# A two-layer attention kernel on eight cores: the last ternary subtractions on VectorE, a new stage plan, eleven f32 heads and a split last store

**Profiler page.** One profiled execution on the slowest core, in us unless ns is written; L12 is line 12 of the kernel. 1 busy time (PEld: TensorE's weight loads), 2 busy tenths in 40 slices (PEclk: granted clock), 3 DMA queues, 4 the chain that ended last, 5 costly groups with the idle time before them and its releaser, 6 DMA issues.

```text
span 86.2 us, 1979 instructions; the slowest of 8 cores (83.0 to 86.2 us)
## 1 busy us (share of the span) xinstructions
PE 73.5 (85%) x521; PEld 47.7 (55%) x521; DVE 58.6 (68%) x181; ACT 43.4 (50%) x96; POOL 31.1 (36%) x54
## 2 busy tenths in 40 slices
PE   2997489899987979999966599999999699696970
PEld 1335188577745736445522384543878387494860
DVE  3354689976638999978779417426745998986770
ACT  0601178973104988797785465694334345502510
POOL 5430699891000004999999000360000342000000
PEclk9999999999999999999999965999999999999999
DMA  0989959957992000000000000000000000001001
GB/s 3 167 261 282 320 172 242 259 139 145 289 257 65 0 0 0 11 0 0 0 0 0 0 8 0 4 0 0 0 8 0 0 0 0 4 4 61 8 0 61
DMA packets 5099, 5.96 MB, mean 69 GB/s; under 512 B 456, under 2 KB 4168, under 8 KB 5080
## 3 DMA queue, kind: packets, MB, share of 16 engines
q1 hardware_dynamic: 4800, 5.49, 24.2%
q10 hardware_dynamic: 288, 0.34, 1.8%
HBM read 3.99 MB, written 1.84 MB: 68 GB/s over the span
## 4 chain that ended last, share of the span: by engine, by line
PE 52%; DMA 13%; DVE 11%; issue 10%; SPq 7%; ACT 3%; POOL 1%; DVEq 1%; ACTq 0%; POOLq 0%
PE pv_bank L964 10%; PE score_bank L923 9%; DMA x_sb<-x 7%; PE max_bank L909 6%; DMA k_stack<-qk_parts 6%; SPq L348 4%; PE max_bank L826 3%; PE turn_max_bank L949 3%; PE max_bank L1080 2%; PE max_bank L1025 2%; PE max_bank L1009 1%; PE score_bank L1072 1%; PE score_bank L1080 1%; DVE k_masked L648 1%; PE max_bank L1010 1%
## 5 line engine op out<-in xcount | busy, mean ns | idle before, releaser
L686 DVE TENSOR_REDUCE neg_max<-max_bank 128x2 f32<-128x512 f32 x32 | 21.4, 689 | 5.6 <-PE max_bank L909 3.3
L569 ACT ACTIVATE probs<-score_bank 128x512 f32<-128x512 f32 x32 | 18.0, 597 | 7.1 <-PE score_bank L923 6.5
L923 PE MATMUL score_bank<-q_stack,k_stack 128*128 128x256 bf16 x64 | 13.9, 282 | 0.5 <-ACT fbv L542 0.5
L964 PE MATMUL pv_bank<-probs,v_hat 128*32 128x256 f32 x128 | 10.2, 397 | 0.4 <-ACT probs L569 0.4
L909 PE MATMUL max_bank<-k_stack,q_stack 128*128 128x256 bf16 x44 | 10.1, 275 | 0.4 <-DMA k_stack<-qk_parts 0.4
L908 PE MATMUL max_bank<-k_masked,q_direct 128*128 128x256 f32 x40 | 9.5, 384 | 0.4 <-DVE neg_max L686 0.4
L908 PEld LDWEIGHTS max_bank<-k_masked,q_direct 128*128 128x128 f32 x40 | 7.4, 190 | 1.8 <-issue 0.8
L923 PEld LDWEIGHTS score_bank<-q_stack,k_stack 128*128 128x128 bf16 x64 | 5.9, 101 | 3.1 <-issue 2.2
L972 PE MATMUL max_bank<-blank 128*128 128x512 bf16 x15 | 5.5, 537 | 2.2 <-DVE blank L608 1.6
L410 POOL TENSOR_TENSOR rstd_f<-var_eps_f,half_pow 128x2 f32<-128x2 f32 x2 | 1.4, 708 | 15.6 <-DVE var_eps_f L626 15.6
L909 PEld LDWEIGHTS max_bank<-k_stack,q_stack 128*128 128x128 bf16 x44 | 4.1, 97 | 4.7 <-issue 3.9
(11 more groups left out here) (228 smaller groups left out, 150.6 us busy)
## 6 DMA issues: line engine op xcount, KB each, us to landing
w_sb<-w SPq DMA_DIRECT2D x1, 904.0 KB, 9.0
qk_parts<-parts SPq DMA_DIRECT2D x4, 192.0 KB, 2.7
q_stack<-qk_parts SPq DMA_DIRECT2D x2, 384.0 KB
k_stack<-qk_parts SPq DMA_DIRECT2D x4, 192.0 KB
w_sb<-w SPq DMA_DIRECT2D x1, 512.0 KB, 6.8
qk_parts<-parts SPq DMA_DIRECT2D x4, 128.0 KB, 2.7
w_sb<-w ACTq DMA_DIRECT2D x1, 266.0 KB, 6.0
x_sb<-x SPq DMA_DIRECT2D x2, 128.0 KB, 4.3
```

Of the source, the lines that this page charges most:

```text
L569: nc.scalar.activation(probs[:, e % PROBS_RING, :], score_bank[e % RING][:, :], ACT.Exp, scale=SCALE).then_inc(exp_done, 1)
L686: nc.vector.tensor_reduce(neg_max[:, m // GROUP, :, m % GROUP], max_bank[m % RING][:, :].rearrange("p (t s) -> p t s", t=TT), AX.X, ALU.ma ...
L923: return nc.tensor.matmul(score_bank[e % RING][:, tile_of(t, S)], k_stack[n][:, half, j, tile_of(t)], q_stack[n][:, j, :], start=True, sto ...
L964: ins = nc.tensor.matmul(pv_bank[32 * c:32 * c + 32, b * S:(b + 1) * S], v_hat[n][:, t, a, 4 * b + c, :], probs[:, (g * GROUP + c) % PROBS ...
```

**Timings so far.**

- three runs, us: 87.83 (87.68 to 88.08)
- the profiled execution: its time, span of its slowest core, us: 87.78, 86.2
- busy PE (TensorE) / DVE (VectorE) / ACT (ScalarE) / POOL: 85% / 68% / 50% / 36%
- chain that ended last: PE, DMA, DVE, issue: 52%, 13%, 11%, 10%
- DVE L686 (row maximum) x32: 21.4 us
- PE L923 scores x64, L964 pv x128: 13.9 us, 10.2 us

**Computes.**

```python
x = x + softmax_attention(layernorm(x))            # Wq Wk Wv Wp, 16 heads
n = layernorm(x); x = x + n @ W.T + pooled(n) @ disha
x = x + linear_attention(layernorm(x))             # q, k = elu(.) + 1
n = layernorm(x)
def bitlinear(x, w):
    scale = clip(mean(abs(w), axis=1, keepdims=True), 1e-5, None)
    tern = clip(round(w / scale), -1, 1)
    return x @ (tern * scale).T
h = bitlinear(n, w_fc) + gate * (n @ v.T @ fast_b.T @ u.T)
r = maximum(h, 0)
x = x + bitlinear(r * r, w_proj)
```

**Change tried.** The two full-width subtractions tern_pos - tern_neg leave POOL and become a VectorE stage "ternary" at steps 33 and 44. Eleven heads are taken in f32, where ten were. There are 21 warm-up products for 13 and one fill round for two. Both halves of a group's pv come three steps after its last score (two and four before); the turned maxima are sent two steps later. Most of the woven stages get other steps: the v projection of sequence 1 goes from step 12 to 2.5, the low-rank product from 11 to 8.5, the second centring product from 9 to 11. The last store is cut by token tile, the first on ScalarE's DMA queue, the second on SyncE's.

```diff
--- before.py
+++ after.py
@@ -58,8 +58,8 @@
 GROUPS_PER_SEQ = H // GROUP
 PROBS_RING = 16
 LAG = 13
-SEND_AFTER = (1, 2, 4)
-DIRECT = 10
+SEND_AFTER = (1, 2, 6)
+DIRECT = 11
 MASKED_BY_DVE = 2
 MASKED_RING = 4
 
@@ -78,21 +78,22 @@
         "y1", "y1scale", "y1turn", "x3", "fc", "relu2_0", "relu2_1", "proj0", "proj1", "out"]
 
 RING = 3
-WARM_UP = 13
+WARM_UP = 21
 WARM_UP_PROJECTION = 2
-FILL = 2
-PV_AFTER = (2, 4)
+FILL = 1
+PV_AFTER = (3, 3)
 
 
 
 
 BESIDE = [("split", 1), ("stack", 0), ("stack", 1), ("pooled", 0), ("consts", 0), ("centre", 0), ("centre", 1), ("lowrank", 0),
           ("v", 1), ("scales", 0)]
-BESIDE_AT = (0, 0, 7, 0, 2, 6, 9, 11, 12, 18)
+BESIDE_AT = (0, 4, 5, 14, 4, 6.5, 11, 8.5, 2.5, 17)
+TERN = [("ternary", 0), ("ternary", 1)]
+TERN_AT = (33, 44)
 PREP = [("fc_raw", 0), ("fc_raw", 1), ("proj_turn", 0), ("proj_turn", 1), ("centre_fc", 0), ("centre_fc", 1)]
-PREP_AT = (45.5, 49.0, 51.0, 52.0, 52.0, 53.5)
-TAIL0_AT = (31.5, 32.5, 33.5, 34, 36, 39, 41, 43, 44, 45, 47.5, 50.5, 53.5, 53.5, 55.5, 56.5, 57.5,
-            58.5, 60, 60, 60)
+PREP_AT = (46, 48, 52.5, 52.5, 53, 54)
+TAIL0_AT = (32.5, 33, 35, 35, 37, 39.5, 42.5, 42.5, 43.5, 44.5, 47, 50.5, 52.5, 54, 55, 57.5, 57.5, 59.5, 59.5, 60.5, 65.5)
 
 
 def plan():
@@ -105,7 +106,7 @@
              [("warm_up", 0), ("stats", 0), ("apply", 0), ("stats", 1), ("qk", 0), ("apply", 1), ("direct", 0), ("split", 0),
               ("qk", 1), ("v", 0)]]
     core = last + LAG
-    timed = [(BESIDE_AT, BESIDE), (PREP_AT, PREP), (TAIL0_AT, [(name, 0) for name in TAIL[1:]])]
+    timed = [(BESIDE_AT, BESIDE), (PREP_AT, PREP), (TERN_AT, TERN), (TAIL0_AT, [(name, 0) for name in TAIL[1:]])]
     for s in range(core + len(PV_AFTER) + len(TAIL)):
         stages = []
         for name, after in zip(("round_max", "rest_max", "send_max"), SEND_AFTER):
@@ -376,11 +377,15 @@
                     sp.dma_start(k_stack[n][rows, half], src[1, half]).then_inc(stack_in[n], 16)
 
             def store(n):
-                sp.wait_ge(x4_done, TT * (n + 1))
-                sp.dma_start(out[n], x4[n][:, :, :]).then_inc(out_done, 16)
+                if n == 0:
+                    sp.wait_ge(x4_done, TT)
+                    sp.dma_start(out[n], x4[n][:, :, :]).then_inc(out_done, 16)
+                else:
+                    sp.wait_ge(x4_done, TT * N)
+                    sp.dma_start(out[n][:, TT - 1], x4[n][:, TT - 1, :]).then_inc(out_done, 16)
 
             run_plan(stages={"split": split, "stack": stack, "out": store})
-            sp.wait_ge(out_done, 16 * N)
+            sp.wait_ge(out_done, 16 * (N + 1))
 
         @block.gpsimd
         def _(pool):
@@ -434,9 +439,6 @@
                     src = w3_sb[:, m * HID:(m + 1) * HID][:, cols]
                     pool.tensor_scalar(tern_pos[:, m, cols], src, half_scale[:, c:c + 1], row_scale[:, c:c + 1], ALU.is_gt, ALU.mult).then_inc(tern_signs, 1)
                     pool.tensor_scalar(tern_neg[:, m, cols], src, neg_half[:, c:c + 1], row_scale[:, c:c + 1], ALU.is_lt, ALU.mult).then_inc(tern_signs, 1)
-                for m in range(2):
-                    pool.wait_ge(tern_signs, 2 * (HC + m))
-                    pool.tensor_tensor(tern[:, m, :], tern_pos[:, m, :], tern_neg[:, m, :], ALU.subtract).then_inc(tern_done, 1)
 
             def x_plus_bp():
 
@@ -589,6 +591,12 @@
                 for t in range(TT):
                     copy(y1T[n][:, tile_of(t)], tail_bank[t][n][:, 0:P], y1_turned, TT * n + t + 1, y1T_done)
 
+            def store_first_tile(n):
+
+                if n == N - 1:
+                    act.wait_ge(x4_done, TT * n + 1)
+                    act.dma_start(out[n][:, 0], x4[n][:, 0, :]).then_inc(out_done, 16)
+
             def relu2(half):
 
                 def stage(n):
@@ -600,7 +608,7 @@
             run_plan(core=core,
                      stages={"apply": apply, "split": split, "consts": consts, "centre": centre, "lowrank": lowrank, "fc_raw": fc_raw_stage,
                              "proj_turn": proj_turn, "centre_fc": centre_fc, "send_max": send_max, "yT": yT_copy, "x2turn": x2turn,
-                             "elu": elu, "state": state, "y1turn": y1turn, "relu2_0": relu2(0), "relu2_1": relu2(1)})
+                             "elu": elu, "state": state, "y1turn": y1turn, "relu2_0": relu2(0), "relu2_1": relu2(1), "out": store_first_tile})
 
         @block.vector
         def _(dve):
@@ -689,6 +697,11 @@
             def group_max(g):
                 return neg_max[:, g, :, :].rearrange("p t (j h) -> p t j h", h=2)
 
+            def ternary(m):
+
+                dve.wait_ge(tern_signs, 2 * (HC + m))
+                nc.vector.tensor_tensor(tern[:, m, :], tern_pos[:, m, :], tern_neg[:, m, :], ALU.subtract).then_inc(tern_done, 1)
+
             def round_max(g):
 
                 dve.wait_ge(max_done, (g + 1) * GROUP)
@@ -815,7 +828,7 @@
                                                    x3[n][:, t, :], ALU.mult, ALU.add).then_inc(x4_done, 1)
 
             run_plan(core=core,
-                     stages={"stats": stats_a0, "apply": apply, "direct": direct, "split": split, "v": v, "scales": scales,
+                     stages={"stats": stats_a0, "apply": apply, "direct": direct, "split": split, "v": v, "scales": scales, "ternary": ternary,
                              "round_max": round_max, "rest_max": rest_max, "yraw": yraw, "yscale": yscale,
                              "x1": x1_stage, "x2": x2_stage, "elu": elu, "state": state, "y1scale": y1scale, "x3": x3_stage,
                              "relu2_0": relu2(0), "relu2_1": relu2(1), "proj0": proj, "out": out_stage})
```

**Outcome.** Faster: a run takes 3.7% less time than it did.

The changed kernel takes 84.41 us (84.37 to 84.57), the kernel before 87.75 us in the same comparison: a ratio of 0.963, 95% interval 0.960 to 0.965, or 3.34 us less. The profiled execution took 84.37 us, and its slowest core spans 82.7 us, for 86.2 us before.

What follows compares the result with a forecast made beforehand. TensorE was taken as the longest part of the chain of waits, with the gain where it stands still: 87.8 - 1.66 - 0.8, about 85.3 us, range 84.0 to 86.8 us.

Steps and rivals of the forecast that it cites:

- VectorE held by POOL: At 45 to 48 us, POOL's subtractions hold up VectorE and TensorE idles before turning y; moving them wins 1.66 us.
- The two subtractions on VectorE: About 0.7 us twice: the first while TensorE turns y, the second in VectorE's gaps among the last scores; no cost counted.
- The start of the scores: Before the first scores, v of sequence 1 (0.61 us) and the low-rank wait (0.54 us) move ahead; 0.8 us won.
- The part read from the rows: At the start of the scores: 0.61 us of v and 0.54 us of low-rank wait, 0.8 of 1.15 us counted.
- The longer warm-up: At the start, eight more products cost 3.05 or about 1.5 us, the shorter mostly hidden before the second transpose; counted zero.
- The woven stages: The moved tail stages of the woven plan: counted as zero in the sum.
- The split store: The last store, at the kernel's end, cut in two: counted as zero in the sum.

**Why the prediction was right, and where it was wrong.**

The main cause of the 3.34 us is that VectorE is no longer held up by POOL's two subtractions. Moved alone, in the kernel before, they brought 87.68 to 84.85 us; put back on POOL, alone, they took the changed kernel from 84.41 to 87.83 us, all of its gain. The new steps of the woven stages won 2.6 us more, and the new start, with its longer warm-up, lost 2.1 us.

- **VectorE held by POOL, 1.66 us counted: right.** The instruction of 8 columns fell from 2.60 to 0.16 us once POOL's subtractions were gone, and the stretch from VectorE's copy of y to TensorE's transpose of it from 3.97 to 2.25 us, 1.72 us. The Trainium skill, "SBUF — State Buffer", section "SBUF: two separate sides", says that VectorE and GpSimd share a pair of ports under an exclusive lock, that a VectorE instruction with two SBUF inputs needs it against a GpSimd instruction that reads SBUF, and that whichever starts first keeps it for its whole instruction while the other waits. Beside POOL's subtractions the trace agrees: on all eight cores the small instruction lasted 2.58 to 2.63 us, until the second of them ended. Beside POOL's comparisons, which make tern_pos and tern_neg, it mostly does not, and the measurement decides; from the kernel before, on its slowest core:

```profile
40.91 2.08 POOL L435 TENSOR_SCALAR tern_pos<-w_sb,half_scale,row_scale 128x512 f32<-128x512 f32 x1
...
41.98 0.16 DVE L700 TENSOR_TENSOR neg_max_parts<-neg_max,neg_max_parts 128x8 bf16<-128x8 f32 x1
```

- **The two subtractions on VectorE, counted as free: right in size, not in place.** They take 0.69 us each, about 0.7 as estimated. Moved alone, the first began at 46.38 us, after y was scaled and as TensorE turned it, as the prediction had it. In the changed kernel it stands ahead of the reciprocals that y needs (45.95 to 46.64 us), and the stretch from the copy of y to its transpose is 3.07 us there. TensorE had pv products to do meanwhile and idled 0.32 us; up to the query, key and value products of layer 1 no time is lost (10.25 us from the copy, for 10.21 us moved alone).
- **What the idle TensorE cost afterwards, not counted: missed.** In the kernel before, TensorE idled 1.64 to 1.70 us on every core, and on three of eight it then ran part of the next 4 us at 1.2 GHz; two cores of the same execution that were level until then parted by 1.57 us. The time is that of the slowest core, and nearly always such a core was the slowest (19 of 20 runs). With the subtractions moved alone, and in the changed kernel, no core fell below a mean clock of 0.99 in four runs each; with them back on POOL, cores fell in all 10 runs. The cores that kept the full clock went from 84.2 to 82.45 us with the subtractions moved alone (medians of their spans). So the one edit is worth 1.7 us of waiting and, through the clock, the rest of its 2.8 us. It is no safeguard against other idle time: with the old steps of the woven stages put back, and the subtractions on VectorE, a core was at 0.98 or less in each of four runs. Why the same idle time is followed by the lower clock on some cores and not on others stays open.
- **The start of the scores, 0.8 us won: wrong in sign.** The part read from the rows came: from the use of the stacked keys to the first score it is 1.75 us for 2.65 us. Of these 0.9 us only 0.3 us go back to the new start; the rest comes with the new places of the pv products and of the sent maxima, since they are there with the old start too (2.05 us), and are not with the old places (2.28 us). But the keys came later, and the first score at 28.64 us for 27.53 us on the slowest cores.
- **The longer warm-up, counted as zero: the step that failed.** The prediction took the 0.79 us of idle time before the second sequence's transpose as slack that hides the eight more products. The first sequence's transpose has none: its tiles were ready soon after 6.5 us, and TensorE was busy with warm-up products until it turned them at 8.66 us. The 21 products took 7.22 us, where 13 took 4.42 to 5.70 us. Queries, keys, the trip through DRAM and the stacked keys follow. With the whole old start put back the kernel took 82.28 us, 2.13 us less. With 13 warm-up products alone the slowest core's span fell by 1.9 us, from 82.75 to 80.85 us, but the time only to 83.43 us; here 2.2 to 2.6 us of the time lie outside the slowest core's span, for 1.5 to 1.7 us in all other kernels, and why stays open.
- **The woven stages, counted as zero: missed.** With the subtractions moved and the old start in both, the plan and the split store together make 84.85 into 82.28 us, 2.57 us. It is visible in three intervals: first use of the stacked keys to first score (2.66 to 2.05 us), first score to the copy of y (16.73 to 15.51 us), copy of y to the query, key and value products of layer 1 (10.21 to 9.74 us), together 2.3 us. The second needs the new pv places: with only the old steps of the tail and of the preparing stages put back into the changed kernel it stayed at 15.65 us. The third needs the new tail steps: with the old ones it was 11.32 us, for 10.25 us in the changed kernel. With both pv halves in one step TensorE's weight loads stand idle before the pv products 8 times instead of 15, as the view of that line shows, of the kernel before and of the changed one (us, times):

```profile
  issue: 4.2, 15
```

```profile
  issue: 2.0, 8
```

- **The split store, counted as zero:** no run isolates it. From the last sum to the end of the slowest core's span it is 2.0 us after (80.79 to 82.74 us) and 2.1 us before (84.02 to 86.15 us); it is at most about 0.2 us.

That the total came out near, 85.3 for 84.41 us, is in good part luck, as the errors on the two sides nearly cancel: about 1.1 us of clock and 2.6 us of woven stages were not counted, against 0.8 us of gain and some 2 us of warm-up that were wrongly booked.

**What to carry to other kernels.**

A small VectorE instruction that lasts as long as a GpSimd instruction beside it is a wait, not work: move the GpSimd instruction, and look also at what the idle TensorE is granted afterwards on every core, since the slowest core sets the time. Count the slack of filler work at the first instruction that queues behind it, not at a later one; here the new start took back 2.1 of the 5.4 us that the other parts won. When a change has several parts, put each back alone: the sum was right to 1 us while one of its parts lost 2 us.

**What the runs showed of the hardware that was not expected.**

- A VectorE conversion with one SBUF input, 128 x 8, is held by POOL's subtractions as well: in the changed kernel with these back on POOL it lasted 3.23 to 3.28 us on all eight cores, through three POOL instructions that follow one another (the rest of a 2.08 us comparison, then about 2.5 us for two subtractions). It did not get in between them. It takes 0.16 or 0.17 us when POOL is idle.
- POOL's comparison of 128 x 512 (one tensor input and two columns of scalars) holds VectorE only at times. Over the traces of all kernels and cores, 75 of 83 of the two-input instructions of 128 x 8 beside it took 0.15 to 0.17 us and the others 0.53 to 0.56 us; the conversions took from 0.16 to 0.82 us. What decides is not shown.
- It works in the other direction too: POOL's power of 128 x 2 lasted 1.03 or 1.04 us each time that VectorE's 0.69 us subtraction ran beside it, and 0.69 or 0.70 us otherwise, as in the kernel before.
- Idle TensorE stretches of 1.66, 2.17 and 2.52 us were each followed by a stretch at half clock on some cores. One of 1.45 us in the changed kernel, while it waited for the keys, was not on that core; nor was one of 2.85 us, before the first stacked keys in the changed kernel with the old steps of the tail. So the length of the idle time alone does not decide it.
